# Query products one pair ahead, a ring of six query tiles, tile numbers by fours, and indices copied by ScalarE

## The diff under test

The ring of query tiles grows from four to six (two places are taken from other buffers); the products of pair k + 1 are issued at step k, those of the next turn's first pair at the end of a turn, and the counter that frees ring places starts at three pairs. VectorE loads four tile numbers ahead of the rescaling and four more after the reductions of pairs 2, 4 and 6. In the last layer ScalarE copies all sixteen indices of a turn, three turns ahead, once the rows that used the old ones have landed, and GpSimd copies none.

```diff
+        norm_work = sb("norm_work", [P, D])
+        mean, rstd, tmp2, shift, root = (norm_work[:, k * TP:(k + 1) * TP] for k in range(5))
...
-        q_ring = [dlast[:, 384:640], dlast[:, 640:896], X[:, 12288:12544], X[:, 12544:12800]]
+        q_ring = [dlast[:, 384:640], dlast[:, 640:896], X[:, 12288:12544], X[:, 12544:12800], norm_work[:, :], ACC[:, 12936:13192]]
+        QR = len(q_ring)
...
-                        sp.dma_start(q_ring[v % 4], q_table[ds(tile[v] * P, P), :]).then_inc(q_in[v % 4], 16)
+                        slot = (turn_[1] * U + v) % QR
+                        sp.dma_start(q_ring[slot], q_table[ds(tile[v] * P, P), :]).then_inc(q_in[slot], 16)
...
                 pe.wait_ge(pair_used, at(turn_, PAIRS, k + 1))
-                for u in range(2):
-                    v = 2 * k + u
-                    pe.wait_ge(q_in[v % 4], at(turn_, 64, 16 * (v // 4) + 16 + QUERY_BASE))
...
+                visits = [n * U + 2 * k + u for u in range(2)]
+                for v in visits:
+                    pe.wait_ge(q_in[v % QR], turn_[0] * (16 * (3 * U // QR)) + (16 * (v // QR) + 16 + QUERY_BASE))
...
                 for k in range(PAIRS):
-                    if main:
-                        lookups(now, k)
+                    if main and k < PAIRS - 1:
+                        lookups(now, k + 1)
+                    elif main and now[1] < TURNS - 1:
+                        lookups(before(now, -1), 0)
                     if sums:
                         blend(before(now, 2), k)
...
-            pe.sem_inc(pairs_ready, 2)
+            pe.sem_inc(pairs_ready, 3)
+            lookups((0, 0), 0)
...
+            def tiles_of(turn_, q):
+                some = regs[4 * q:4 * q + 4]
+                v.load(some, tile_of[0:1, ds(at(turn_, U, 4 * q), 4)])
+                return [v.snap(r, min_val=0, max_val=TILES - 1) for r in some]
+
             def scaled(turn_):
-                v.load(regs[0:U], tile_of[0:1, ds(at(turn_, U, 0), U)])
-                tile = [v.snap(r, min_val=0, max_val=TILES - 1) for r in regs[0:U]]
+                tile = tiles_of(turn_, 0)
...
                         reduce(now, k)
+                    if sums and k in (2, 4, 6):
+                        tile += tiles_of(old, k // 2)
...
                     pool.wait_ge(product3, turn(i, c, U, h * HALF + HALF))
-                    lo = c * U + h * HALF
-                    pool.tensor_copy(idx48[:, lo:lo + HALF], idx_tab[:, ds(turn(i, c, U, h * HALF), HALF)]).then_inc(idx_set, 1)
-                    pool.wait_ge(idx_set, turn(i, c, 2, h + 1))
+                    pool.wait_ge(idx_set, turn(i, c, 1, 1))
...
+            def indices(i, c, ahead):
+                act.copy(idx48[:, c * U:(c + 1) * U], idx_tab[:, ds(turn(i, c, U, ahead * U), U)]).then_inc(idx_set, 1)
+
+            for c in range(3):
+                indices(0, c, 0)
...
                 act.wait_ge(w_ready, turn(i, c, 1, 2))
+                if not last:
+                    for h in range(2):
+                        act.wait_ge(half_in[2 * c + h], i * (16 * HALF) + (KV_ROWS[c] + 16 * HALF))
+                    act.sem_inc(weights_asked, 1)
+                    indices(i, c, 3)
                 for k in range(U):
```

More of the change, by code:

```diff
@@ L420, in build_program @@
         pen_in = slot_out[6:9]
-        q_in = slot_out[0:4]
+        q_in = slot_out[0:6]
         seg_pen_in = slot_out[11:14]
@@ L1401, in lookups @@
                 pe.wait_ge(pair_used, at(turn_, PAIRS, k + 1))
-                for u in range(2):
-                    v = 2 * k + u
-                    pe.wait_ge(q_in[v % 4], at(turn_, 64, 16 * (v // 4) + 16 + QUERY_BASE))
-                for u in range(2):
-                    v = 2 * k + u
-                    m = pe.matmul(bank[1 + (n * PAIRS + k) % 3][:, u * D:(u + 1) * D], nodesT[:, v, :], q_ring[v % 4],
+                visits = [n * U + 2 * k + u for u in range(2)]
+                for v in visits:
+                    pe.wait_ge(q_in[v % QR], turn_[0] * (16 * (3 * U // QR)) + (16 * (v // QR) + 16 + QUERY_BASE))
+                for u, v in enumerate(visits):
+                    m = pe.matmul(bank[1 + (n * PAIRS + k) % 3][:, u * D:(u + 1) * D], nodesT[:, 2 * k + u, :], q_ring[v % QR],
                                   start=True, stop=True)
@@ L1465, in show @@
                 if turn_[1] > 0:
-                    act.wait_ge(pairs_ready, at(turn_, PAIRS, 4 * h + 4 + 2 - PAIRS))
+                    act.wait_ge(pairs_ready, at(turn_, PAIRS, 4 * h + 4 + 3 - PAIRS))
                 act.activation(nodesT[:, h * HALF:(h + 1) * HALF, :].rearrange("p u n -> p (u n)"),
@@ L1608, in multiply @@
                     v.wait_ge(half_in[2 * (n % 3) + h], turn_[0] * (16 * HALF) + 16 * HALF * (n // 3 + 1))
-                v.wait_ge(pairs_ready, at(turn_, PAIRS, 2 + k + 1))
+                v.wait_ge(pairs_ready, at(turn_, PAIRS, 3 + k + 1))
                 keys = slots(n, 2 * k, 2)[:, :, 0:D]
@@ L1653, in attention_vector @@
             v.memset(lev_b[:, :, :], -BIG)
-            v.memset(ACC[:, :], 0.0)
+            v.memset(ACC[:, 0:TILES * AW], 0.0)
+            v.memset(ACC[:, 13192:13200], 0.0)
             st.link(v.memset(lev_f[:, :, :], -BIG))
@@ L2286, in _ @@
             sp.wait_ge(blended, 3 * U + VISITS - U - HALF)
-            sp.wait_ge(pairs_ready, 2 + PAIRS * TURNS)
+            sp.wait_ge(pairs_ready, 3 + PAIRS * TURNS)
             sp.dma_start(X[:, :].rearrange("p (t d) -> p t d", d=D), x_kept.rearrange("(t p) d -> p t d", p=P)).then_inc(x_in, 16)
```

## The computation

```python
# third layer
Q = (x @ Wq).reshape(n, H, D); K = (x @ Wk).reshape(n, H, D); V = (x @ Wv).reshape(n, H, D)
scores = jnp.einsum('ehd,ehd->eh', Q[dst], K[src]) * SCALE          # H = 8, D = 32
attn_max = jnp.zeros((n, H), scores.dtype).at[dst].max(scores)
w = jnp.exp(scores - attn_max[dst])
w = w / (jnp.zeros((n, H), w.dtype).at[dst].add(w)[dst] + 1e-08)
out = jnp.zeros((n, H, D), msg.dtype).at[dst].add(V[src] * w[:, :, None])
# last layer (loops added to the edges)
e = jax.nn.leaky_relu(a_src[src] + a_dst[dst], NEG_SLOPE)
ex = jnp.exp(e - segment_max(e, dst)[dst]); alpha = ex / segment_sum(ex, dst)[dst]
agg = segment_sum(alpha[:, None] * xp[src], dst)
```

## The kernel as it stood

| what | before |
|---|---|
| median of three runs | 8442.67 us (8439.74 to 8451.01) |
| profiled execution | 8443.13 us, span 8441.4 us |
| busy in the span: PE, DVE, ACT, POOL | 74%, 55%, 26%, 22% |
| attention, 5200 to 6100 us: PE, DVE, ACT, POOL busy | 590.22, 701.68, 370.16, 464.94 us |
| last layer, 7150 to 8000 us: PE, DVE, ACT, POOL busy | 596.93, 517.21, 260.96, 625.89 us |
| load of sixteen tile numbers on VectorE in the chain of waits (L1577) | 1.10 us |
| last layer: one index copy; usual gap between two gathers; from the end of the gather before a copy to the next gather | 0.20; 0.30; 1.01 us |
| last layer: two exponentials (L2032) of turns that follow one another | begin at 7601.85 and 7622.55 us |
| one gather on GpSimd, either layer | about 0.95 us |

### Profiler output for the unedited kernel

One profiled execution on the slowest core, in us unless ns is written; L12 is line 12 of the kernel. 1 busy time (PEld: TensorE's weight loads), 2 busy tenths in 40 slices (PEclk: granted clock), 3 DMA queues, 4 the chain that ended last, 5 costly groups with the idle time before them and its releaser, 6 DMA issues.

```text
span 8441.4 us, 152288 instructions
## 1 busy us (share of the span) xinstructions
PE 6276.6 (74%) x35779; PEld 4533.3 (54%) x35780; DVE 4621.5 (55%) x12389; ACT 2223.5 (26%) x5318; POOL 1897.9 (22%) x2330
## 2 busy tenths in 40 slices
PE   5466666898877889979997766666666846776766
PEld 4111111687876778768786644444444733444444
DVE  8899999312211231231115477777777565566656
ACT  0366666200000010010001244434441312333333
POOL 0100000000000000000001355545550017777750
PEclk5555555898899889889999888888888876677678
DMA  1244444455798655435552677767772004444431
GB/s 56 80 133 131 133 133 131 161 202 198 269 388 342 258 212 201 147 130 201 181 202 76 212 225 230 227 218 224 227 228 69 0 30 116 116 117 115 115 87 55
DMA packets 675550, 1387.64 MB, mean 164 GB/s; under 512 B 149277, under 2 KB 523085, under 8 KB 623818
## 3 DMA queue, kind: packets, MB, share of 16 engines
q1 hardware_dynamic: 565232, 1053.06, 35.6%
q0 software_dynamic: 107904, 330.32, 13.2%
q10 hardware_dynamic: 2178, 2.08, 0.1%
HBM read 1183.73 MB, written 202.18 MB: 164 GB/s over the span
## 4 chain that ended last, share of the span: by engine, by line
PE 42%; DVE 19%; issue 16%; DMA 10%; DVEq 6%; POOL 4%; ACT 2%; SPq 1%; ACTq 0%; POOLq 0%
PE bank L1051 23%; PE bank L1152 4%; POOL arena L1958 3%; DMA ACC<-joins_d 3%; DMA X<-q_table 3%; PE bank L2019 2%; PE bank L1407 2%; PE bank L1441 2%; DMA arena<-joins_d 2%; DVE arena L877 2%; DVE arena L904 2%; DVE ACC L1594 1%; ACT arena L873 1%; PE bank L1133 1%; DVE arena L650 1%
## 5 line engine op out<-in xcount | busy, mean ns | idle before, releaser
L1051 PE MATMUL bank<-arena 128*128 128x384 bf16 (+2 forms) x9800 | 1342.5, 298 | 148.5 <-DVE arena L1023 114.1
L1051 PEld LDWEIGHTS bank<-arena 128*128 128x128 f16 x9800 | 1168.8, 145 | 307.2 <-DVE arena L1023 115.6
L1098 DVE TENSOR_REDUCE node_max<-bank 128x128 f32<-128x384 f32 (+2 forms) x392 | 169.4, 432 | 2096.9 <-PE bank L1056 2096.9
L1051 PE MATMUL bank<-arena,ACC 128*128 128x384 bf16 (+2 forms) x9800 | 1053.5, 269 | 100.4 <-DMA ACC<-joins_d 53.1
L858 PE MATMUL bank<-arena 128*128 128x392 f16 x1568 | 777.3, 505 | 386.9 <-DVE arena L877 239.7
L1051 PEld LDWEIGHTS bank<-arena,ACC 128*128 128x128 f16 x9800 | 956.3, 149 | 189.4 <-issue 46.1
L1958 POOL DMA_INDIRECT arena<-xp_table,arena x832 | 849.9, 1021 | 315.5 <-issue 222.3
L1176 ACT ACTIVATE arena<-bank 128x256 f32<-128x256 f32 (+3 forms) x600 | 202.3, 337 | 2645.4 <-PE bank L1133 2434.4
L873 ACT CAST arena<-bank 128x392 f16<-128x392 f32 x1568 | 749.6, 486 | 457.7 <-DVE arena L904 214.7
L1169 POOL COPY arena<-ACC 128x256 f32 (+3 forms) x250 | 80.5, 323 | 3367.8 <-DVE ACC L1102 2771.9
L2019 PE MATMUL bank<-arena 128*128 128x258 f32 x1664 | 671.4, 538 | 203.4 <-DVE ACC L2155 146.7
(11 more groups left out here) (418 smaller groups left out, 9473.2 us busy)
## 6 DMA issues: line engine op xcount, KB each, us to landing
arena<-counts_d SPq DMA_DIRECT2D x200, 1568.0 KB, 6.1
ACC<-counts_d SPq DMA_DIRECT2D x200, 1568.0 KB, 6.9
counts_d<-arena SPq DMA_DIRECT2D x1568, 98.0 KB, 1.7
arena<-seqb_d SPq DMA_DIRECT2D x105, 512.0 KB, 6.2
dlast<-q_table SPq DMA_DIRECT2D x416, 128.0 KB
X<-q_table SPq DMA_DIRECT2D x416, 128.0 KB, 3.3
arena<-xp_table,arena POOLq DMA_INDIRECT x832
kv_table<-arena SPq DMA_DIRECT2D x50, 256.0 KB, 2.0
```

The costliest lines, as they stand in the source:

```text
L1051: m = pe.matmul(got[:, 0:3 * w], weights[:, s, :], hsplit[:, s * 3 * w:(s + 1) * 3 * w], start=(s == 0), stop=(extra_rows and s == TILES - 1))
```

## Measured

The kernel now needs 2.5% less time.

The changed kernel takes 8230.83 us (median of four runs, 8225.56 to 8234.26) against 8441.2 us of the kernel before on the same chip: a ratio of 0.9749 with a 95% interval of 0.9733 to 0.9766, 210 us less. The profiled execution's span fell from 8441.4 to 8228.0 us, by 213.4.

What follows compares the result with a forecast made beforehand. VectorE was taken to set the pace in the attention, with GpSimd's gathers close behind, and GpSimd in the last layer. Savings of 125 + 25 + 60 = 210 us gave 8232 us, between 8140 and 8345.

Steps and rivals of the forecast that it cites:

- The sum: Whole kernel: 125 us for query products, 25 for tile loads and 60 for the last layer give 210 us less, 8232 us.
- The wait for the products: Attention, VectorE: four fifths of the 3.0 us wait for query products in each of 52 turns goes, 125 of 158 us.
- The tile loads: Attention, VectorE before the rescaling: smaller loads of tile numbers save 0.8 us in 52 turns, 41 us, counted as 25.
- GpSimd's half turn of gathers: Attention: GpSimd needs about 22 us of gathers in a turn of some 30, which limits how far a turn shrinks.
- GpSimd in the last layer: Last layer: GpSimd is the limit; dropping 104 index copies frees 0.71 us each, 74 us, counted as 60.
- the other engines' loop: Last layer: at 20.7 us in one turn it is then close to GpSimd's 21.5, so 60 us are counted.
- The slower ending: Attention: next turn's first products catch ScalarE's node-row wait, 5.2 us a turn, 268 us against 210, about 8500 us; slower 0.03.

## Review

### Why the total came out as predicted, and three of its steps did not

The main cause of the 210 us: the query products no longer hold VectorE up, which is worth 135 us (8302.0 us against 8436.8 with the products a pair ahead and the ring of six alone), and GpSimd no longer copies indices in the last layer, which is worth 93 us (8343.3 us with that alone). The two add up: both together without the smaller loads gave 229 us. The smaller loads of tile numbers, four at a time, gave nothing in the attention, and with them the last layer took about 17 us longer.

- **The sum.** Predicted were 8232 us as 125 + 25 + 60 = 210 us less; 8230.8 were measured. The terms did not come out so: in the changed kernel's trace the attention gave 137 us and the last layer 75, where the sum had 150 and 60. That the total agrees to 1 us is luck: one term of 25 us that gave nothing and a loss of about 17 us that was not foreseen stood against two terms that were 10 and 33 us too small.
- **The wait for the products.** VectorE's wait for the query products was read as 3.0 us in each of 52 turns, of which four fifths would go. It went altogether (88.1 us in 900 before, 2.6 after), and 135 us for 125 is close. The reason given, that a tile asked for two pairs ahead lands too late, was only a part, and by the runs the smaller one. With the ring of six alone TensorE waited for no query load, and VectorE still waited 88.4 us for products in 1340 us, 2.0 us a wait, where the kernel before has 133.3; in the timeline the product stands in TensorE's program order behind a blend (the sum of weighed values by node) and behind transposes; that run gained 68 us. With the products a pair ahead alone, at a ring of four, VectorE's wait vanished, but TensorE waited 147.5 us of 1340 for loads and the blends came late behind it; that run gained 92 us. Only both together give 135.
- **The tile loads: the step that failed.** The prediction took 0.8 us a turn off the loads and counted 25 us. The load did shrink, from 1.10 to 0.34 us in front of the rescaling, and the wait there fell by 39 us in 1340. But with the loads at sixteen again the attention took 1503.7 us against 1502.7: the time went to other waits of VectorE, above all for gathered rows, which stood at 18 to 20 us with sixteen and at 49 with four. With ScalarE also copying the attention's gather indices, so that GpSimd starts sooner, these waits fell to 36 us and the attention to 1485.4 us; so the start of the gathers makes about a quarter of them, and what makes the rest was not isolated. The prediction named this limit, GpSimd's half turn of gathers, as what would cap the gain, and then counted 25 us across it. Also, most of the 3.3 us a turn that it laid to the loads was something else: of 139.2 us in 1340 before, 92.8 us are left in 15 waits of about 6 us at the end of the loop body.
- **GpSimd in the last layer.** That it alone sets the pace there was right for the kernel before: in 850 us it waited 6.4 us for another engine. The term of 60 us was sized too low. A copy cost more than the one that was looked at (27.7 + 84.7 us in 104 is 1.08 us, not 1.01), and with the index copies alone moved the other engines' loop, for fear of which 74 became 60, did not stand in the way: the layer took 98 us less, 10 us of them in the gathers themselves, and GpSimd waited 7.6 us for TensorE in all of it.
- **What the whole kernel gave back.** In the changed kernel the last layer took only 75 us less. Two kernels load by fours, this one and the one whose gather indices ScalarE copies in both layers: they took 1151 and 1152 us for it, at a mean granted TensorE clock of 0.67 and 0.68. The two with the same last layer and loads of sixteen, that with the index copies alone moved and the changed kernel with its loads put back, took 1127 and 1134 us at 0.74 and 0.73. In the changed kernel the other engines' loop does stand in the way, as the prediction feared: GpSimd waits 29.9 us for TensorE against 7.6, and the last sum starts 45.1 us after the last gather, where it is 34.4 with the loads put back. So the smaller loads cost about 17 us in a layer that they don't touch, by one trace of each kernel. That the lower clock goes with it is shown; what brings it about is not, nor whether the clock is the cause. In both kernels with loads by fours VectorE's sums also wait longer for one of its own steps in the layer, 22.2 us against 16.2 in both others. VectorE's program ahead of the layer is longer by the three loads a turn, and no run took that apart from the loads.
- **The slower ending.** TensorE held up by the next turn's first products, which wait for ScalarE's node row, didn't come about: in 1340 us of the attention, in the changed kernel, no wait of these products for ScalarE is seen.

### What to carry to other kernels

When an engine that works in program order delivers late, look both at when its input lands and at what stands ahead of it in its own order: curing the one alone gave 68 us and the other alone 92, and only both gave the 135. Before counting the time that a freed engine gains, find the next wait in the same turn; a stage where VectorE, once its products came in time, already waited 18 to 20 us in 1340 for gathered rows had no 25 us to give to smaller loads. Time each part alone and read it by stage, since here a total that came out to 1 us hid one part that was worth nothing and two that were worth more than counted.

### What the runs showed of the hardware

The end of a loop body cost VectorE about 6 us each time. The chain of the changed kernel shows it between the branch of the loop (L1315) and the next load of tile numbers (start, us, what):

```profile
5497.02 0.06 DVEq L1315
5497.08 5.99 issue
5503.07 0.07 DVEq L1315
...
5503.18 0.34 DVEq L1579
```

In 1340 us that is 92.8 us in 15 waits, as much as all that was left of other waits on VectorE (93.1 us). In the kernel before the same place cost 5.5 to 7.4 us each of 14 times, with the load of sixteen numbers in it, so none of the parts of the change took it away. The Trainium skill, on the page "Runtime: NRT & Kernel Launch" in the section "Instruction fetch mechanics", says that a taken branch to code outside of what the engine has loaded stalls until that code is fetched. The trace agrees so far as the pause stands at the branch and in one turn of three, which is once for each passage of the loop; no run here changed the length of the body.

A stage's mean granted clock can differ where only another stage was changed: 0.67 or 0.73 in the same last layer, with 17 us between them. Both are means of a clock that swings within a turn: in slices of 5 us of the changed kernel's layer, from 7203 to 7333 us, it lies between 0.50 (1.2 GHz, the lower of the two levels) and 0.97. Means of 0.67 and 0.74 also stood side by side in two stretches of 200 us of one run, that with the products a pair ahead and the ring of six alone, so a difference of this size does not by itself point to the loads.
